# A recommender forward pass: one weight stream into eight slots, rests computed in place, cross layers summed in PSUM

### What does this kernel compute?

```python
x0 = concat([user_emb[u], item_emb[it], num_feats * num_W + num_b, cat_tables[j][cat_j]])  # D = 2624
x = x0
for i in range(4):                        # cross layers, Wc[i] is 2624 x 2624
    x = x0 * (x @ Wc[i] + bc[i]) + x
h = relu(x0 @ W0 + b0)                    # W0 is 2624 x 1024
for i in range(3):                        # dense layers, Wh[i] is 1024 x 1024
    h = relu(h @ Wh[i] + bh[i])
return sigmoid(concat([x, h]) @ Wf + bf)
```

### Which lines change?

- The weights are laid out beforehand as one array in the order of use, so that each transfer is one contiguous block, with one run of bytes for each partition. Dense layers are cut into two halves of 512 columns (Ma and Mb and so on), whose tiles hold four or five row tiles side by side. The three phases N0, N1, N2 become one.
- There are eight raw slots, and w_lo has the addresses of raw: VectorE writes the rest over the raw tile. A slot is loaded again when TensorE is done with its tile. w_hi keeps three slots.
- A half tile has its first columns on partitions 0 to 63 and the other columns on 64 to 127; its matmuls have 64 rows.
- Banks 0 to 5 are not cleared between L0, L1 and L2, since x is x0 times (1 + the sum of the layers' products): VectorE alone reads x out, and GpSimd's sums go. Bank 6 is for dense halves, bank 7 for all transposes; the second half of a dense layer stands inside the next cross layer, and so do most transposes of x and h.
- Biases of L1, L2 and the dense layers come in by a matmul with a selecting matrix. The last sum over columns is done by matmuls that give one row of 128, and the output is stored from that row. Small inputs are loaded on ScalarE's queue in place of SyncE's.

```diff
-SLOT = D + 4
-RAW, SPLIT, TMP = 5, 3, 3
+SLOT = 2640
+RAW, HEADS = 8, 3
...
+CROSS = [438, 438, 436, 438, 438, 436]
...
+PHASES = [
+    Phase("NM", ("w0", 0), "num", [BANK, BANK], DENSE_BANK, NUM_PAIRS[:2] + [[(NUM_ROWS[6], 6)], NUM_PAIRS[2]], half=2,
+          cuts={0: 0}, loads={0}),
+    Phase("N0", ("wc", 0), "num", CROSS, 0, NUM_ORDER, half=5, cuts={6: TWOS}),
+    Phase("L0", ("wc", 0), "x0", CROSS, 0, UP, cuts={13: TWOS}),
+    Phase("Ma", ("w0", 0), "x0", [BANK], DENSE_BANK, UP_FIVES),
+    Phase("Mb", ("w0", 0), "x0", [BANK], DENSE_BANK, UP_FIVES, col0=BANK),
+    Phase("L1", ("wc", 1), "x1", CROSS, 0, X_ORDER, half=19, cuts={20: TWOS}),
+    Phase("H0a", ("wh", 0), "h0", [BANK], DENSE_BANK, H_FOURS),
+    Phase("H0b", ("wh", 0), "h0", [BANK], DENSE_BANK, H_FOURS, col0=BANK),
+    Phase("L2", ("wc", 2), "x2", CROSS, 0, X_ORDER, half=19, cuts={20: TWOS}),
+    Phase("H1a", ("wh", 1), "h1", [BANK], DENSE_BANK, H_FOURS),
+    Phase("H1b", ("wh", 1), "h1", [BANK], DENSE_BANK, H_FOURS, col0=BANK),
+    Phase("N3", ("w3t", 0), "num", CROSS_L3, 0, NUM_ORDER, half=5, cuts={6: TWOS}),
+    Phase("H2a", ("wh", 2), "h2", [BANK], DENSE_BANK, H_FOURS),
+    Phase("H2b", ("wh", 2), "h2", [BANK], DENSE_BANK, H_FOURS, col0=BANK),
+    Phase("L3", ("w3t", 0), "y", CROSS_L3, 0, UP[:-3] + [L3_LAST] * 4, spans=L3_SPANS,
+          cuts={10: TWOS, 11: 0, 12: 0, 13: 0, 14: 0}, loads={11, 12, 13, 14})]
 PH = {ph.name: ph for ph in PHASES}
 
-
-IN_L0 = {9: "N0", 11: "N1", 12: "N2"}
+INSIDE = {("L1", 7): "Mb", ("L2", 7): "H0b", ("N3", 2): "H1b", ("L3", 3): "H2b"}
+ORDER = ["NM", "N0", "L0", "Ma", "L1", "H0a", "L2", "H1a", "N3", "H2a", "L3"]
...
+TURNS = {("N0", 5): [("x0", 0)], ("L0", 1): [("x0", 1)], ("L0", 5): [("x0", 2)], ("L0", 8): [("x0", 3)],
+         ("Ma", 1): [("x1", 0)], ("L1", 1): [("x1", 1)], ("L1", 3): [("x1", 2)], ("L1", 5): [("x1", 3)],
...
+SPLITS = {("N0", 6): [("x0", 0)], ("L0", 2): [("x0", 1)], ("L0", 6): [("x0", 2)], ("L0", 9): [("x0", 3)],
+          ("L1", 0): [("x1", 0)], ("L1", 2): [("x1", 1)], ("L1", 4): [("x1", 2)], ("L1", 6): [("x1", 3)],
...
-        w_hi, w_lo = sb("w_hi", [P, SPLIT, SLOT], f32r), sb("w_lo", [P, SPLIT, SLOT], f32r)
+        w_lo = nc.alloc_sbuf_tensor_at("w_lo", [P, RAW, SLOT], f32r, offset=nc.sbuf_base - RAW * SLOT * 4)
+        w_hi = sb("w_hi", [P, HEADS, SLOT], f32r)
...
+                    sp.wait_ge(s_pe, pe_after(i - RAW))
...
+                for n, (a, b) in enumerate(ph.transfers(t)):
+                    src = stream[AT_STREAM[i] + P * a:AT_STREAM[i] + P * b].rearrange("(p c) -> p c", p=P)
+                    sp.dma_start(slot(raw, i, a, b), src).then_inc(loaded(i, n)[0], 16)
...
-            sp.dma_start(out, res[:]).then_inc(s_stored, 16)
+            sp.dma_start(out.rearrange("p c -> c p"), res[:]).then_inc(s_stored, 16)
...
-            for layer, products_before in (("L1", 0), ("L2", 6)):
-                for c in range(6):
-                    a, b = PH[layer].at[c], PH[layer].at[c] + CROSS[c]
-                    prod = tmp[:, c % TMP, 0:CROSS[c]]
-                    pool.wait_ge(s_prod, products_before + c + 1)
-                    if c == 5 and layer == "L1":
-
-                        nc.gpsimd.tensor_tensor(x[:, D:D + HALF], prod[:, CROSS[c] - HALF:], x[:, D:D + HALF], ALU.add)
-                    nc.gpsimd.tensor_tensor(x[:, a:b], prod, x[:, a:b], ALU.add).then_inc(s_x, 1)
...
+            act.dma_start(idx[:], idx_in).then_inc(s_idx, 16)
...
+                nc.vector.scalar_tensor_tensor(x[:, a:b], z, 1.0, x0[:, a:b], ALU.add, ALU.mult).then_inc(s_x, 1)
...
+                    nc.vector.tensor_tensor(slot(w_lo, i, a, b), slot(raw, i, a, b), slot(w_hi, i, a, b),
+                                            ALU.subtract).then_inc(s_lo, 1)
...
+                before = IN_TURN.index((kind, q)) - 1
+                if before < 0:
+                    pe.wait_ge(s_num, 2)
+                    pe.wait_ge(s_ident, 16)
+                else:
+                    pe.wait_ge(s_rest[IN_TURN[before][0]], IN_TURN[before][1] + 1)
...
+            def bias_rows(ph, c, p0, n, mark, start):
+
+                k = slice(p0, p0 + 2 * n)
+                w = ph.chunks[c]
+                return nc.tensor.matmul(ps[:, ph.bank0 + c, 0:w], sel[k, mark, :], rows[k, 0:w], start=start, stop=False,
+                                        skip_group_check=not start)
...
+                if half:
+                    chunks = [c for pair in zip(range(middle), range(middle, ph.n_chunks)) for c in pair]
...
+                def product(c, st, pos, moving, off, start=False, stop=False):
+
+                    a, n = off + ph.at[c], ph.chunks[c]
+                    where = slice(0, P)
+                    if half:
+                        where = slice(0, HALF) if c < middle else slice(HALF, P)
+                        a -= ph.at[middle] if c >= middle else 0
+                    return nc.tensor.matmul(ps[:, ph.bank0 + c, 0:n], st[where, pos, :], moving[where, a:a + n],
+                                            start=start, stop=stop, skip_group_check=ph.name in ("L1", "L2"))
...
+                if opens and ph.name in ("L1", "L2"):
+                    pe.wait_ge(s_sel, 1)
+                    pe.wait_ge(s_rows, 96)
+                    for c in range(N_CROSS):
+                        pe.wait_ge(s_x, X_DONE["L0" if ph.name == "L1" else "L1"] + c + 1)
+                        bias_rows(ph, c, L1_AT if ph.name == "L1" else L2_AT, N_CROSS, c, False)
+                    first = False
...
-                            product(c, hi[:, FULL, :], wh_t, 0)
-                            mm = product(c, hi[0:HALF + 2, FULL + 1, :], wl_t[0:HALF + 2], 0, stop=True)
...
+                        product(c, hi, pos, heads, off)
+                        if lo is not None:
+                            product(c, lo, pos, heads, off)
+                        mm = product(c, hi, pos, rests, off, stop=(j == len(slabs) - 1))
...
+            for k in list(range(N_CROSS, 8)) + list(range(N_CROSS)):
+                pe.wait_ge(s_part, k - N_CROSS + 1 if k >= N_CROSS else k + 3)
+                mm = nc.tensor.matmul(ps[0:1, TURN_BANK, 0:P], part[:, k:k + 1], ident[:], start=(k == N_CROSS),
+                                      stop=(k == N_CROSS - 1))
+            mm.then_inc(s_logit, 1)
...
+            tile = np.zeros((P, split), f4)
+            tile[:HALF] = w[row:row + HALF, ph.col0:ph.col0 + split]
+            tile[HALF:, :ph.cols - split] = w[row:row + HALF, ph.col0 + split:ph.col0 + ph.cols]
...
+        blocks += [tile[:, a:b].reshape(-1) for a, b in ph.transfers(t)]
+    stream = np.concatenate(blocks)
```

More of the change, by code:

```diff
@@ L97, in pieces @@
         n, w = len(self.tiles[t]), self.width(t)
-        if (self.name, t) in (("NM", 0), ("M0", self.n_tiles - 1)) or (self.name == "L3" and self.closes(t)):
+        if n > 1 and t in self.cuts:
             return [(j * w, (j + 1) * w) for j in range(n)]
-        if (self.name, t) == ("L3", self.first_closing - 1) or (self.is_half(t) and len(self.chunks) == 6):
-            return [(self.at[c], self.at[c + 2]) for c in (0, 2, 4)]
+        if t in self.cuts:
+            ends = [self.at[c] for c in self.cuts[t]]
+            return list(zip([0] + ends[:-1], ends))
@@ L102, in pieces, with transfers, singles @@
         return [(0, n * w)]
[L105 to L110, removed]
+    def transfers(self, t):
+        return self.pieces(t) if t in self.loads else [(0, len(self.tiles[t]) * self.width(t))]
+def singles(rows, first=0):
+    return [[(row, first + k)] for k, row in enumerate(rows)]
 NUM_ROWS = list(range(NUM0, CAT0, P))
-NUM_TRIPLES = [[(NUM_ROWS[k], k) for k in ks] for ks in ((0, 1, 2), (3, 4, 5), (6,))]
@@ new lines @@
+ALL_ROWS, H_ROWS = list(range(0, D, P)), list(range(0, MLP, P))
+NUM_ORDER = singles(NUM_ROWS[:5]) + [[(NUM_ROWS[6], 6)], [(NUM_ROWS[5], 5)]]
+X_ORDER = singles(ALL_ROWS[:19]) + [[(ALL_ROWS[20], 20)], [(ALL_ROWS[19], 19)]]
+UP = singles(LOOKED_UP)
+UP_FIVES = [[s for (s,) in UP[a:b]] for a, b in ((0, 5), (5, 10), (10, 14))]
+H_FOURS = [[s for (s,) in singles(H_ROWS)[a:b]] for a, b in H_GROUPS]
+NUM_PAIRS = [[(NUM_ROWS[k], k), (NUM_ROWS[k + 1], k + 1)] for k in (0, 2, 4)]
+L3_LAST = [s for (s,) in UP[-3:]]
@@ L149 @@
-PIECES_BEFORE, PE_BEFORE = [0], [0]
+for _name in ORDER:
+    for _t in range(PH[_name].n_tiles):
+        if (_name, _t) in INSIDE:
+            TILES += [(PH[INSIDE[(_name, _t)]], _k) for _k in range(PH[INSIDE[(_name, _t)]].n_tiles)]
+        TILES.append((PH[_name], _t))
+PIECES_BEFORE, PE_BEFORE, AT_STREAM = [0], [0], [0]
 for _ph, _t in TILES:
@@ L152 @@
     PE_BEFORE.append(PE_BEFORE[-1] + (_ph.spans[_t][1] - _ph.spans[_t][0] if _ph.closes(_t) else 1))
[L153 to L158, removed]
+    AT_STREAM.append(AT_STREAM[-1] + P * len(_ph.tiles[_t]) * _ph.width(_t))
+IN_LOADS = [i for i, (_ph, _t) in enumerate(TILES) if len(_ph.transfers(_t)) > 1]
+BIAS_ROW0, _row = {}, 0
```

(239 more changed lines are left out.)

482 lines of the change are left out of this document (167 added, 315 removed), and 12 rows, old and new, of tables (SPLITS, SPLIT_TURNED, TURNS).

### What did one profiled run look like?

How to read it: one execution, slowest core, us unless ns; L and a number is a source line. 1 busy time by engine, 2 the same in 40 slices (tenths; PEclk the granted TensorE clock), 3 DMA queues, 4 the chain that set the end, 5 groups by cost and what they waited for, 6 DMA issues and landing times.

```text
span 438.2 us, 4458 instructions; the slowest of 8 cores (431.2 to 438.2 us)
## 1 busy us (share of the span) xinstructions
PE 384.1 (88%) x1764; PEld 332.8 (76%) x1764; DVE 340.2 (78%) x219; ACT 281.0 (64%) x210; POOL 72.9 (17%) x49
## 2 busy tenths in 40 slices
PE   1859796997999999999797999999896968999992
PEld 1439575875888999889685899999774856799991
DVE  3276567797898978877789988867589979977881
ACT  4255566766758776796794876656584687466740
POOL 3888800000000300200009000000019000000000
PEclk9988999898899999999998999999998999899998
DMA  7999999999999999999999999999999999999920
GB/s 194 252 317 332 282 341 319 283 303 328 346 347 338 331 339 334 333 339 346 285 362 333 343 335 343 342 333 334 247 347 333 309 341 317 340 338 343 326 108 0
DMA packets 24240, 135.41 MB, mean 309 GB/s; under 512 B 3322, under 2 KB 4860, under 8 KB 15252
## 3 DMA queue, kind: packets, MB, share of 16 engines
q1 hardware_dynamic: 23288, 134.09, 92.9%
q0 software_dynamic: 896, 0.92, 1.6%
q10 hardware_dynamic: 36, 0.13, 0.1%
HBM read 134.99 MB, written 0.13 MB: 308 GB/s over the span
## 4 chain that ended last, share of the span: by engine, by line
DMA 35%; PE 25%; DVE 22%; ACT 10%; issue 3%; POOL 2%; SPq 1%; ACTq 0%; DVEq 0%
DMA raw<-wc 28%; PE ps L710 24%; DVE w_lo L649 18%; ACT w_hi L529 7%; DMA raw<-w 4%; DMA raw<-w3t 3%; POOL x L413 2%; ACT w_hi L525 1%; ACT w_hi L524 1%; DVE xT_hi L619 1%; DVE w_hi L649 1%; PE ps L666 1%; DVE xT_lo L445 1%; DVE tmp L581 1%; ACT tmp L425 0%
## 5 line engine op out<-in xcount | busy, mean ns | idle before, releaser
L649 DVE TENSOR_TENSOR w_lo<-raw,w_hi 128x2624 fp32r<-128x2624 f32 (+11 forms) x121 | 292.3, 2442 | 78.2 <-ACT w_hi L529 76.2
L529 ACT CAST w_hi<-raw 128x2624 fp32r<-128x2624 f32 (+9 forms) x115 | 233.8, 2049 | 120.4 <-DMA raw<-wc 57.2
L710 PE MATMUL ps<-w_hi,xT_hi 128*128 128x438 f32 (+1 forms) x252 | 60.1, 366 | 4.2 <-ACT w_hi L529 3.2
L710 PE MATMUL ps<-w_lo,xT_hi 128*128 128x438 f32 (+3 forms) x252 | 59.4, 364 | 0.6 <-DVE w_lo L649 0.6
L710 PE MATMUL ps<-w_hi,x0T_hi 128*128 128x438 f32 (+2 forms) x196 | 52.8, 380 | 6.4 <-DVE x0T_lo L445 3.0
L710 PEld LDWEIGHTS ps<-w_hi,xT_hi 128*128 128x128 f32 x252 | 47.1, 189 | 9.5 <-issue 4.7
L710 PE MATMUL ps<-w_hi,xT_lo 128*128 128x438 f32 (+1 forms) x240 | 54.1, 360 | 0.0
L710 PE MATMUL ps<-w_lo,x0T_hi 128*128 128x438 f32 (+2 forms) x196 | 50.2, 370 | 1.3 <-DVE w_lo L649 1.3
L710 PE MATMUL ps<-w_hi,x0T_lo 128*128 128x438 f32 (+2 forms) x196 | 50.9, 369 | 0.0
L710 PEld LDWEIGHTS ps<-w_lo,xT_hi 128*128 128x128 f32 (+1 forms) x252 | 47.1, 189 | 4.8 <-DVE w_lo L649 2.2
L710 PEld LDWEIGHTS ps<-w_hi,xT_lo 128*128 128x128 f32 x240 | 45.3, 189 | 2.5
(11 more groups left out here) (75 smaller groups left out, 205.6 us busy)
## 6 DMA issues: line engine op xcount, KB each, us to landing
raw<-wc SPq DMA_DIRECT2D x54, 1312.0 KB
raw<-w3t SPq DMA_DIRECT2D x16, 1313.0 KB
raw<-wh SPq DMA_DIRECT2D x12, 1024.0 KB
raw<-w SPq DMA_DIRECT2D x8, 1024.0 KB
raw<-wc SPq DMA_DIRECT2D x4, 1314.0 KB
raw<-w3t SPq DMA_DIRECT2D x8, 438.0 KB, 12.1
raw<-wc SPq DMA_DIRECT2D x2, 1308.0 KB
raw<-w SPq DMA_DIRECT2D x4, 512.0 KB, 8.8
```

Of the source, the lines that this page charges most:

```text
L529: nc.scalar.copy(slot_view(w_hi, i, cols=cols), slot_view(raw, i, cols=cols)).then_inc(s_hi, 1)
L649: nc.vector.tensor_tensor(slot_view(rests, i, rest_rows, cols), slot_view(raw, i, rows, cols), slot_view(w_hi, i, rows, cols), ALU.subtrac ...
L710: return nc.tensor.matmul(ps[:, ph.bank0 + c, 0:n], stationary, moving[:, a:a + n], start=start, stop=stop)
```

### How long did it take before?

| what | value |
|---|---|
| time, median of 3 runs | 439.79 us |
| span of the profiled execution, slowest core | 438.2 us (cores: 431.2 to 438.2) |
| busy share: TensorE, VectorE, ScalarE, GpSimd | 88%, 78%, 64%, 17% |
| moved by DMA, mean rate | 135.41 MB, 309 GB/s |
| chain that ended last | DMA 35%, TensorE 25%, VectorE 22%, ScalarE 10% |

### Did it help?

The kernel now needs 7.5% more time.

The changed kernel took 473.65 us (four runs, 472.07 to 475.39) against 440.36 us before (now the median of four runs): a ratio of 1.0745, with an interval of 1.0709 to 1.0781. It is 33.3 us slower where 15 us faster had been forecast. Times and ratios are of executions in the chip's faster state: in a few, such as one of 483.29 us with the ReLUs moved, the cores of one die had a granted clock of 0.79 to 0.82 where the others had 0.95 to 0.96, and the time was some per cent longer.

What follows compares the result with a forecast made beforehand. The prediction took the kernel to be bound by its weight transfers; gains of 4 + 2.5 (start), 4.5 (half tiles), 3 (end) and 1 (GpSimd's sums) made 15 us off 438.2: 425 us, range 412 to 438.

Steps and rivals of the forecast that it cites:

- the time follows the rate of the transfers: Whole kernel: bound by weight transfers, 134.09 MB at 336 GB/s being 399 us of a span of 438.2.
- slack: TensorE's 1764 matmuls would take 353 us at its good pace; VectorE is busy 340 us, ScalarE 281.
- nearly always: SyncE, which waits for slots: deeper buffering helps only where the queue had run dry; no separate size.
- The stated way to the other side: Shared transpose bank: 22 turns cost TensorE 1 us each uncovered, start wins nothing, about 450 us; slower by over 1% 0.10.
- The start: First 40 us at 269 GB/s, 8.0 us short of 336: about 4 us to be won; gathers stay.
- The dips at the half tiles: Three 5 us windows at 230, 200 and 227 GB/s, 5.2 us short of 336 together: 4.5 us counted.
- the stream from 40 to 90 us: The 50 us after the first 40, at 305 GB/s, 4.6 us short of 336: about 2.5 us to be won.
- The store of the result: End: 128 separate values take 6.7 us, one row about 3, less a hop through TensorE: 3 us gained.

### Why was the prediction wrong?

The forecast was 425 us, from 15 us of gains in the stream and at the ends; 473.65 us was measured.

- **The main cause: ScalarE takes each ReLU right behind TensorE.** ScalarE casts the heads of the weight tiles and does the ReLUs in one order. The changed kernel puts the ReLU of a dense half in front of the next tile's cast, so ScalarE waits until TensorE is through with that half, and TensorE then waits for a cast. Six such waits took ScalarE 50.2 us. The kernel before took its ReLUs two tiles later, and waited 3.8 us for them; the prediction does not name this part of the change. With the six ReLUs alone moved one or two tiles later the kernel took 446.83 us: 26.8 of the 33.3 us. The same order put into the kernel before made that slower by some 10 us.
- **The step that failed: that TensorE, VectorE and ScalarE have slack, so that the time follows the rate of the transfers and the change can only win where that rate sags and at the two ends.** For TensorE the slack was read from its best 50 us (353 us for all matmuls at that pace; it was busy 394.4 in the changed kernel), for VectorE and ScalarE from their busy time. ScalarE was busy 57% of the span in the slower kernel and still set the pace, because its casts came at the wrong time. Three head slots let ScalarE run up to three tiles ahead of TensorE; that a ReLU right behind TensorE takes this lead away at six places was put at nothing. (SyncE waiting "nearly always" for a slot was also read too high: the row given is 218.4 us, half of the span of 438.2; with its other rows it is 340.)
- **The stated way to the other side was the right kind with the wrong member.** It blamed the transposes in the one shared bank, ahead of which ScalarE may not cast, at 1 us for each of 22 turns (groups of transposes), with a start that wins nothing: 450 us. The start did worse than that, and taking 14 of the turns a tile later gave 5.6 us once the rest was repaired; the ReLUs, of the same form, cost 26.8.
- **The start was sized with the wrong sign.** 4 us were to be won in the first 40 us by eight slots, no wait for the bias split and N0 in whole rows; that the small inputs move to ScalarE's queue was put at nothing. Issued there while the stream's transfers keep the DMA engines busy (share 0.95), they landed late: the marks, issued at 5.6 us, were used at 45.7, and VectorE's rests stood behind them. With the small inputs back ahead of the stream the kernel took 462.43 us, 11.2 less; the first 40 us still ran at 269 GB/s, as before the change, so that the 4 us were not won either. The Trainium skill, in "DMA: Bandwidth & Descriptors", section "Issuing engines are not separate DMA queues", says that transfers started by different engines run on the same 16 engines and interleave; the trace agrees in that a queue of their own did not spare the biases the stream, with 25 us from issue to use.
- **Part of the loss is TensorE's clock.** The granted clock was 0.93 to 0.95 on the cores, against 0.95 to 0.97 before; it was 0.81 from 40 to 90 us, after TensorE had been busy 11 of the first 40 us, and 0.50 from 146 to 150, behind the first late ReLU, where six matmuls took 2.53 us instead of the 1.47 that they took with the ReLUs moved. With only the ReLUs moved, the cores' clock was 0.96 to 0.97 and TensorE's busy time for the same 1818 matmuls 383.5 us instead of 394.4; its idle time went from 77.9 to 61.5. So of the 27 us some 11 lay in longer matmuls and 16 in waiting; that all of the 11 are the clock's is not shown. The Trainium skill, in "TensorE: Matmul & The Clock Gate", section "What's actually happening", says that the clock follows how busy TensorE has recently been; the rows agree, with 0.81 behind those 11 of 40 us and 1.00 from 90 to 140, where it was busy 49 of 50.
- **What was right.** The dips at the half tiles (those with 64 rows of weights) are gone: with the small inputs ahead of the stream, ReLUs and transposed groups taken later and the four groups of y (the left side of the last cross layer) spaced, the 5 us windows in which half tiles are loaded run at 337 to 344 GB/s where three had 200 to 230. Contiguous blocks, 128 partitions and no bias rows beside them came together; which of them does it was not tried. In the same run the stream from 40 to 90 us rose from 305 to 329, worth 3.6 us (50 x 24 / 336). The store of the result waits 0.9 us where it had waited 6.7; the 3 us put for it stood on no row. That run took 428.86 us, 2.4% less than the kernel before and 4 us over the forecast. The sum of gains came close in part by luck, since the start gave nothing and the store more than was counted, and what the new order costs had been left out of it.

### What carries over to other kernels?

An engine that prepares tiles for another must not meet, in its own order, a step that waits for that other engine's newest result: put such a step some tiles later, at most as many as there are buffers between the two (here one or two tiles, with three head slots; other distances were not tried), and count these places before counting busy time. Load what is small ahead of a deep stream of large transfers, not beside it, and keep what is needed late out of the way of what is needed first. When a layout change makes a kernel slower, compare the places at which each engine waits before giving up the layout; here it was worth some 10 us (2.4%) once the small inputs, the ReLUs, the groups of y and the transposed groups had been put in another order.

### What did the runs show of the hardware that was not expected?

Matmuls over 64 rows that alternate between partitions 0 to 63 and 64 to 127 took half the time of matmuls over 128 rows, as if they ran in pairs. The half tile at the end of L1 in the changed kernel:

```profile
242.07 0.86 PE L588 MATMUL ps<-w_hi,xT_hi 64*128 64x438 f32 x6
242.77 0.76 PE L588 MATMUL ps<-w_hi,xT_lo 64*128 64x438 f32 x6
243.36 0.76 PE L588 MATMUL ps<-w_lo,xT_hi 64*128 64x438 f32 x6
```

A group of six starts 0.70 and 0.59 us after the one ahead of it. Six over 128 rows in the same layer:

```profile
162.95 1.36 PE L588 MATMUL ps<-w_lo,xT_hi 128*128 128x438 f32 x6
164.15 1.36 PE L588 MATMUL ps<-w_hi,xT_hi 128*128 128x438 f32 x6
```

These are 1.20 us apart, at the same granted clock of 1.00. So three products of a half tile take 2.0 us (242.07 to 244.05), less than two over 128 rows (2.4), and the third product, new in this kernel, cost nothing. Few rows alone do not do it: in the kernel before, a matmul over 66 rows between two over 128 took 0.20 us from start to start (222.34 to 222.54), as long as they did.

A result of 128 values stored as one row took 0.9 us of waiting, against 6.7 us as 128 separate values. The changed kernel:

```profile
SPq L200 <- DMA prob<-res: 0.9, 1, 0.9
```
